# First mixing's keys: two scaling products per group on POOL in place of DVE

### What does this kernel compute?

```python
kn = _normalize(k) * scale
vN = v1 / N
kv_mod = jnp.einsum('bhni,bhnj,bhne->bhije', kn, kn, vN)
kv = jnp.einsum('bhnd,bhne->bhde', kn, vN)
vsum = jnp.sum(vN, axis=-2)[:, :, None, :]
```

### What was edited?

The two scaling products of a group are issued by POOL, with the waits that stood before them on DVE. DVE no longer waits for them ahead of the first tile's `vals`, but between those and the first `phi`. The load of the next group waits also for POOL's products of this group. The written elements of `double` are the same; only the order of the dimensions in the view is another.

```diff
--- before.py
+++ after.py
@@ -726,6 +726,7 @@
                 def group(g):
 
                     after(sp, vals_ready, g * GT)
+                    after(sp, s.doubled, g)
                     for n in range(2):
                         sp.dma_start(kv[:, n, :, :], k.mix_qkv[bass.ds(g * GN, GN), n * C:(n + 1) * C]
                                      .rearrange("(t p) c -> p t c", p=P)).then_inc(kv_in, 16)
@@ -737,6 +738,18 @@
                     pool.memset(phi[:, u, :, FEAT - 1:FEAT], 1.0).then_inc(consts, 1)
                 pool.memset(zeros[:, :], 0.0).then_inc(zeroed, 1)
 
+                def group(g):
+                    pool.wait_ge(kv_in, 32 * (g + 1))
+
+                    after(pool, phi_ready, g * GT)
+                    after(pool, line_ready, g * GT)
+                    heads = double.rearrange("p t h (two d) -> p t h d two", two=2)
+                    for n in range(2):
+                        ins = pool.tensor_tensor(heads[:, :, :, :, n], kv[:, 0, :, :].rearrange("p t (h d) -> p t h d", h=H0),
+                                                 spread(k.factor[:, bass.ds(g * GT, GT), 0, :], 3, D0), ALU.mult)
+                    ins.then_inc(s.doubled, 1)
+                loop(pool, NG, group)
+
             @block.scalar
             def _(ac):
                 def group(g):
@@ -755,12 +768,7 @@
                     features(dv, double[:, j], phi[:, BUF3[j]], phi_ready)
 
                 def group(g):
-                    keys = kv[:, 0, :, :]
                     dv.wait_ge(kv_in, 32 * (g + 1))
-
-                    after(dv, phi_ready, g * GT)
-                    after(dv, line_ready, g * GT)
-                    feature_double(dv, g, keys, k.factor[:, bass.ds(g * GT, GT), 0, :], double, s)
                     for j in range(GT):
                         n, u = g * GT + j, BUF3[j]
 
@@ -768,6 +776,8 @@
                         dv.tensor_scalar(vals[:, u, :, 0:1], spread(k.share[:, bass.ds(n, 1)], 1, H0), 1.0, None, ALU.mult)
                         dv.tensor_scalar(vals[:, u, :, 1:VW], kv[:, 1, j, :].rearrange("p (h d) -> p h d", h=H0),
                                          k.share[:, bass.ds(n, 1)], None, ALU.mult).then_inc(vals_ready, 1)
+                        if j == 0:
+                            dv.wait_ge(s.doubled, g + 1)
                         feature(n, j)
                 loop(dv, NG, group)
                 dv.wait_ge(summed, NT)
```

### What does the profiler show before the change?

How to read it: one execution, slowest core, us unless ns; L and a number is a source line. 1 busy time by engine, 2 the same in 40 slices (tenths; PEclk the granted TensorE clock), 3 DMA queues, 4 the chain that set the end, 5 groups by cost and what they waited for, 6 DMA issues and landing times. The chain is left out here.

```text
span 4686.5 us, 65218 instructions
## 1 busy us (share of the span) xinstructions
PE 3325.5 (71%) x17517; PEld 2385.4 (51%) x17518; DVE 2348.8 (50%) x4019; ACT 1558.6 (33%) x3561; POOL 1636.2 (35%) x1605
## 2 busy tenths in 40 slices
PE   5877777669978889999767466666545666641893
PEld 2466566338856657777556344444344444421562
DVE  3587888875542112222479655555563333352333
ACT  1344444105532222222157343444103333321330
POOL 1177777100001000000000477777006777734004
PEclk9999999989989989999865688888756767765996
DMA  3366666210020000000034233333262333352113
GB/s 113 119 190 178 186 187 190 69 37 13 6 76 0 0 1 1 0 0 0 17 113 151 79 89 92 89 87 87 84 200 85 93 94 93 95 159 104 55 57 103
DMA packets 196345, 397.95 MB, mean 85 GB/s; under 512 B 35865, under 2 KB 96520, under 8 KB 196232
## 3 DMA queue, kind: packets, MB, share of 16 engines
q0 software_dynamic: 83840, 248.54, 18.5%
q1 hardware_dynamic: 112424, 148.40, 9.7%
HBM read 348.42 MB, written 48.79 MB: 85 GB/s over the span
## 5 line engine op out<-in xcount | busy, mean ns | idle before, releaser
L498 POOL DMA_INDIRECT sums_rows<-z_table,sums_index x896 | 950.3, 1061 | 308.3 <-issue 262.2
L557 PE MATMUL sums_p_sum<-sums_weighted,sums_hot 128*128 128x260 f32 (+1 forms) x1792 | 612.9, 502 | 469.7 <-DVE sums_weighted L2126 424.1
L557 PEld LDWEIGHTS sums_p_sum<-sums_weighted,sums_hot 128*128 128x128 f32 x1792 | 432.6, 251 | 638.2 <-issue 537.1
L2126 DVE TENSOR_TENSOR sums_weighted<-sums_rows,second_odds 128x1024 f32<-128x1024 f32 x224 | 274.4, 1225 | 503.0 <-DMA sums_rows<-z_table,sums_index 376.0
L498 POOL DMA_INDIRECT attend_first_rows<-kv_table,attend_first_index x448 | 463.5, 1035 | 153.9 <-issue 130.9
L546 PE MATMUL attend_first_p_look<-first_node,attend_first_hotT 128*128 x904 | 233.2, 403 | 140.6 <-DVE attend_first_product L656 140.2
L510 ACT ACTIVATE sums_distance<-kept_lane,edges_rel 128x128 f32<-128x128 f32 x904 | 288.4, 389 | 2.6 <-PEq L123 1.7
L1364 ACT ACTIVATE experts_act<-experts_pW,experts_offset,experts_scale 128x640 f32<-128x640 f32 x160 | 141.4, 884 | 409.1 <-PE experts_pW L1411 409.1
L2013 PE MATMUL odds_banks<-odds_es_parts,odds_hots 128*128 128x100 bf16 (+1 forms) x2688 | 187.7, 234 | 122.7 <-DVE odds_hots L1861 66.4
L546 PEld LDWEIGHTS attend_first_p_look<-first_node,attend_first_hotT 128*128 128x128 f32 x904 | 168.8, 196 | 203.8 <-issue 184.2
L1326 DVE SCALAR_TENSOR_TENSOR experts_y<-experts_pS,experts_gate,experts_y 128x256 f32<-128x256 f32 x200 | 96.8, 484 | 347.8 <-PE experts_pS L1435 347.8
(11 more groups left out here) (413 smaller groups left out, 6208.3 us busy)
## 6 DMA issues: line engine op xcount, KB each, us to landing
odds_cast<-rows_dram SPq DMA_DIRECT2D x224, 256.0 KB, 3.5
sums_rows<-z_table,sums_index POOLq DMA_INDIRECT x896, 2.8
mix_qkv<-project_first_outs SPq DMA_DIRECT2D x25, 384.0 KB, 2.5
slots<-route_zeros SPq DMA_DIRECT2D x60, 128.0 KB, 1.7
slot_experts_rows<-slots SPq DMA_DIRECT2D x60, 128.0 KB
results<-slot_experts_y SPq DMA_DIRECT2D x58, 128.0 KB
attend_first_rows<-kv_table,attend_first_index POOLq DMA_INDIRECT x448, 3.7
kv_table<-project_first_outs SPq DMA_DIRECT2D x25, 256.0 KB, 2.0
```

The costliest lines, as they stand in the source:

```text
L498: pool.indirect_dma_start(t.rows[:, u, m, :], None, table, bass.IndirectOffsetOnAxis(ap=t.index[:, half, at:at + 1], axis=0)).then_inc(s.r ...
L557: ins = pe.matmul(t.p_sum[:, u % 2 * BP + m, 0:width], t.hot[:, u % DEEP, c, :], t.weighted[:, u % 2, c, 0:width], start=n == 0, stop=n == ...
L2126: dv.tensor_tensor(t.weighted[:, u % 2, :, 0:C].rearrange("p m (h d) -> p m h d", h=H), t.rows[:, u, :, :].rearrange("p m (h d) -> p m h d ...
```

### How fast was the old version?

| | before |
|---|---|
| time, median of 3 | 4686.55 us (4683.14 to 4688.14) |
| time of the profiled execution | 4688.28 us |
| its span | 4686.5 us |
| the stage, 858 to 1022 us | 164 us |
| busy there: DVE, PE, ACT, POOL | 141.35, 113.58, 9.20, 0.00 us |
| granted TensorE clock there | 0.91 |

### What happened to the run time?

Change in run time: +0.27%.

The changed kernel takes 4695.18 us (median of 20 runs, 4682.88 to 4705.35); the kernel before took 4683.75 us beside it (20 runs, 4670.23 to 4696.53). The ratio is 1.0027, 95% interval 1.0016 to 1.0037: slower, by 7.5 to 17.3 us of 4683.75. The profiled execution took 4695.2 us with a span of 4693.5 us, against 4688.28 and 4686.5 us before.

What follows compares the result with a forecast made beforehand. DVE was taken to bound the stage (busy 141 of 164 us); 2.7 us more from load to phi for each of 5 groups, about 13.5, plus 2 for TensorE, gave +15 on 4686.55: 4702 us, range 4693 to 4717.

Steps and rivals of the forecast that it cites:

- The path: From a group's landed load to its first phi: POOL starts at the same landing, kv and double being single buffers; 3.47 us before.
- The first vals hide behind POOL: At each group's start DVE makes only the first vals during POOL's products, so the vals add nothing to load to phi.
- POOL's product at 3.0 us and a handover of 0.2 us: Load to first phi: two products 6.0 us plus handover, 6.2 in place of 3.47 us; about 13.5 us over 5 groups.
- The way to no slowdown that it named: POOL runs a scaling product in about 2 us; load to phi 4.2 us, time near 4690 us; no separate chance given.
- 2 us for TensorE after longer pauses: TensorE idles longer at each group's start and a lower granted clock may add a little: 2 us in all.
- The loads are not held up: Later groups' loads: the added wait is long past when the last vals are made, so it costs nothing.

### Why was the prediction right?

The prediction was 4702 us, in a range of 4693 to 4717, slower with a chance of 0.80; 4695.18 us was measured against 4683.75 us beside it. Direction and mechanism were right; the size was too large: 15 us more were forecast, 11.4 us measured, and the trace accounts for 7 to 8 of them.

**Main cause.** The pair of scaling products takes 4.69 us on POOL and 2.90 us on DVE, it stands between a group's landed load and its first phi, and no older work hides it: in each group the engine that makes it sat idle until the load landed. From load to first phi the second group takes 4.82 us instead of 3.47; over five groups that is 23.90 instead of 17.15 us, 6.75 us more. Two runs show that it is the products' engine: with the products back on DVE and every other edit of the change kept, the five groups took 16.31 us and the kernel 4679.72 us against 4683.53 us before; with a third, unused product on POOL they took 35.44 us, and the kernel 4704.97 us against 4680.87 us before.

**The path, right.** The prediction said that DVE bounds the stage and that POOL could not start before the load lands, since `kv` and `double` are single buffers. In the trace POOL waits for the load in each of the five groups, and phi starts 0.03 to 0.07 us after POOL's second product.

**The first vals hide behind POOL, right, with a surprise.** The prediction let DVE make the first tile's `vals` while POOL works. They do hide, although the larger one is stretched from 0.35 to 2.5 us beside POOL. With DVE made to wait for POOL ahead of the vals, load to phi was 5.30 us in place of 4.82. Per group the pair costs 4.69 - 2.90 = 1.79 us more; hiding the vals and a shorter handover give 0.44 us of it back.

**POOL's product at 3.0 us and a handover of 0.2 us, too large.** The prediction put 3.0 us on each of the two products and 0.2 us on handing over to DVE. This is the mis-sized term: 2.34 us and 0.03 us were measured. The price was taken from POOL operations of the same 128x1280 size elsewhere in the kernel (2.87 to 2.96 us at their shortest), which are additions and not products. The products here also read one operand with an inner step of zero, the same factor 32 times. Which of the two makes the difference was not tried. Two products thus cost 4.69 us where 6.0 were put, and the term came out at 6.75 us in place of 13.5. The Trainium skill, GPSIMD Engine Reference, section 3.1, gives 4497 ns for POOL's addition of 2048 fp32 elements; scaled to 1280 that is an estimate of 2.81 us. One line of additions in this kernel fits it (2.89 us median), the products here do not (2.34 us).

**The way to no slowdown that it named, half true.** The prediction's strongest rival was that POOL might run this product in about 2 us, because its inner dimension reads one factor unchanged; load to phi would then be 4.2 us and the time near 4690 us. The measured 2.34 us and 4.82 us lie nearer to this rival than to the 3.0 us and 6.2 us of the forecast, yet they still left a slowdown.

**2 us for TensorE after longer pauses, not shown.** The prediction added 2 us for TensorE holding DVE up more after longer pauses. In the profiled pair DVE's waits for TensorE's sums grew from 6.00 to 7.49 us, and the granted clock of the stage was 0.87 instead of 0.91. But they were 3.99 us with the products back on DVE and 5.89 us with the third product, which had the longest pauses. They do not follow the length of the pause, and each kernel was profiled once, so the 1.49 us cannot be put down to the change.

**The loads are not held up, right.** The prediction said that the added wait of the next load is long past when it is asked for. DVE's waits for the four later loads were 8.92 us before and 8.68 after.

Up to the last phi the trace accounts for 8.0 us: 6.75 from load to phi, 1.49 for TensorE, less 0.24 for the loads. Up to the next stage's first product it is 7.0 us. The measured interval is 7.5 to 17.3 us: 8.0 lies just inside its lower end, 7.0 just below it. Whether the few us up to the medians' difference of 11.4 are real is open; with the third product too the medians moved by more than the stretch, 24.1 against 17.6 us, within the interval there. The place inside the range owes something to these few us: 4683.75 + 8.0 is 4691.8 us, just below 4693. The direction and the mechanism do not depend on them.

### What carries over to other kernels?

As this case shows it, moving work to an idle engine pays only where that work can run beside something; where both ends are fixed, here by single buffers, the idle engine's lower speed is added to the path, less what the old engine can do meanwhile (here 1.79 us per group, less 0.44). That a second buffer would change this was not tried. Before pricing an offload, look for the moment at which its input lands and the moment at which its output is needed: if little of the old engine's work lies between, the change is nearly a plain exchange of durations. And splitting such work between POOL and DVE was no cure here, since the two took turns: with one product on each the kernel took 4683.53 us, the same as before the change.

### What did the runs show of the hardware?

POOL and DVE did not run these products side by side. With one product on each, started within 0.04 us of each other, the one that began second was recorded for 3.65 us (POOL, 2.34 alone) or 3.66 us (DVE, 1.49 alone), whichever it was: late by 1.31 of DVE's 1.49 us, or by 2.17 of POOL's 2.34 us. The one that began first kept its own length. The Trainium skill, SBUF — State Buffer, section "Who interferes with whom", says that a DVE instruction with two SBUF inputs contends with a POOL instruction that reads SBUF, and that this contention is an exclusive lock in which the order of issue decides who blocks. The trace agrees, to the 0.2 us by which the delay falls short of the other's whole product.

DVE's scaling of the values by one number per partition (128x256, 0.35 us) was also held beside POOL, to 2.5 us: it ended 0.16 us after POOL's first product (891.76 + 2.52 = 894.28, with POOL's 4.69 us from 891.78 half done at 894.12). In the first group even the 128x8 operation beside it took 2.34 us in place of 0.17. POOL's pair lost at most 0.05 us by it. So beside an operation on POOL a small DVE instruction can take several times its own length; here that was nearly all hidden, because POOL's second product still ran.

The order of DVE's work alone was worth a little: with the products behind the first vals in place of ahead of them, load to phi fell from 3.47 to 3.26 us in four of the five groups.
